# Expert tiles in three classes, eight early layer norm groups, 17 node tiles in the tail

**Profiler page.** The page is one execution under the profiler, slowest core; times in us unless marked ns, Lnnn a source line. Parts: engine busy times, 40 slices in busy tenths (PEclk is TensorE's granted clock), DMA queues, the critical chain, the costliest instruction groups (busy, mean ns, idle before and its releaser), DMA issues.

```text
span 2981.2 us, 35992 instructions
## 1 busy us (share of the span) xinstructions
PE 2730.3 (92%) x10988; PEld 1908.2 (64%) x10988; DVE 1296.6 (43%) x3101; ACT 394.6 (13%) x1028; POOL 1775.0 (60%) x1835
## 2 busy tenths in 40 slices
PE   3899687789999999899999999999999997999995
PEld 1468555556666666465655555544588886999994
DVE  6567534544455455434334443310154433343565
ACT  2510000000000000000000000000054332333442
POOL 5777777777777777777777777774023222332330
PEclk9999898899999999999999999999999997999997
DMA  9788656555655655556666554322376547888894
GB/s 288 151 276 294 224 179 199 175 176 166 205 195 179 210 184 189 193 169 192 182 195 183 172 155 134 93 80 87 121 229 179 162 145 209 255 247 248 289 304 158
DMA packets 487052, 571.85 MB, mean 192 GB/s; under 512 B 92503, under 2 KB 391133, under 8 KB 486574
## 3 DMA queue, kind: packets, MB, share of 16 engines
q1 hardware_dynamic: 233618, 367.07, 40.0%
q10 hardware_dynamic: 191148, 173.81, 18.1%
q0 software_dynamic: 62096, 28.66, 3.8%
HBM read 372.95 MB, written 200.56 MB: 192 GB/s over the span
## 4 chain that ended last, share of the span: by engine, by line
PE 87%; issue 5%; DVE 3%; DMA 2%; ACTq 1%; SPq 1%; DVEq 1%; POOL 0%; ACT 0%; POOLq 0%
PE row L1455 35%; PE row L1458 18%; PE col L1468 9%; PE col L1481 8%; PE row L1561 6%; PE col L1570 6%; PE row L1418 2%; PE eq L1552 1%; ACTq L766 1%; DMA adj<-zeros 1%; PE row L1510 1%; POOL slot_in L741 0%; DVE room L1140 0%; PE col L1592 0%; PE col L1411 0%
## 5 line engine op out<-in xcount | busy, mean ns | idle before, releaser
L731 POOL DMA_INDIRECT adj<-tot_all,idx_all x1612 | 1544.4, 958 | 512.1 <-issue 490.7
L1455 PE MATMUL row<-room 128*128 128x512 f32 x2352 | 1053.4, 609 | 109.6 <-issue 109.0
L1455 PEld LDWEIGHTS row<-room 128*128 128x128 f32 x2352 | 458.2, 196 | 679.7 <-issue 677.7
L1458 PE MATMUL row<-room 128*128 128x256 f32 x2450 | 539.8, 380 | 4.7 <-DMA room<-adj 4.7
L1458 PEld LDWEIGHTS row<-room 128*128 128x128 f32 x2450 | 467.5, 191 | 90.2 <-issue 28.5
L1140 DVE TENSOR_TENSOR room<-row,room 128x256 f32<-128x256 f32 x49 | 20.8, 424 | 962.0 <-PE row L1458 962.0
L747 POOL DMA_INDIRECT moe_out<-room x113 | 133.8, 1184 | 304.8 <-DVE room L1334 300.3
L741 POOL DMA_INDIRECT slot_in<-room,pos_t x98 | 95.4, 973 | 328.8 <-DVE pos_t L1241 306.2
L1481 PE MATMUL col<-room 128*128 128x256 f32 x1254 | 284.7, 384 | 0.7 <-DVE room L1140 0.7
L1468 PE MATMUL col<-room 128*128 128x256 f32 x1196 | 266.8, 381 | 15.8 <-DVE room L1140 15.8
L1150 DVE TENSOR_TENSOR G<-col,G 128x512 f32<-128x512 f32 x234 | 161.5, 690 | 271.0 <-PE col L1481 137.7
(11 more groups left out here) (194 smaller groups left out, 1602.7 us busy)
## 6 DMA issues: line engine op xcount, KB each, us to landing
room<-adj SPq DMA_DIRECT2D x422, 448.0 KB, 3.8
adj<-zeros ACTq DMA_DIRECT2D x45, 3136.0 KB, 14.0
room<-in_L_ffn_w SPq DMA_DIRECT2D x110, 512.0 KB, 5.0
adj<-tot_all,idx_all POOLq DMA_INDIRECT x1612
room<-adj SPq DMA_DIRECT2D x159, 128.0 KB, 2.3
room<-adj SPq DMA_DIRECT2D x45, 384.0 KB, 3.3
room<-slot_in SPq DMA_DIRECT2D x113, 129.0 KB, 4.1
room<-in_L_ffn_b SPq DMA_DIRECT2D x113, 128.0 KB, 4.6
```

The source lines that it names most:

```text
L731: pool.indirect_dma_start(adj[:, :], bass.IndirectOffsetOnAxis(ap=idx_all[:, col:col + 1], axis=0), tot_all[:, col:col + 1], None).then_in ...
L1455: last = pe.matmul(row_bank[w % 2][:, :].rearrange("p (h d) -> p h d", h=2), block_, yz(s), start=(s == 0), stop=(s == W - 1))
L1458: last = pe.matmul(row_bank[w % 2][:, D:2 * D], block_, yz(s)[:, 1, :], start=(s == 0), stop=(s == W - 1))
```

**Old kernel.**

| | before |
|---|---|
| median of 3 runs | 2982.89 us (2975.61 to 2986.1) |
| the profiled execution's own time | 2983.04 us |
| its span | 2981.2 us |
| PE busy | 2730.3 us, 92% |
| DVE busy | 1296.6 us, 43% |
| ACT busy | 394.6 us, 13% |
| POOL busy | 1775.0 us, 60% |
| chain that ended last: PE | 87% |
| mean DMA traffic over the span | 192 GB/s |

**Computes.**

```python
def gnn(x, edge_src, edge_dst, edge_val, W, bias):
    h, output = x, 0
    for k in range(2):
        h = segment_sum(edge_val[:, None] * h[edge_src], edge_dst)
        output = output + h @ W[k]
    return output + bias

def ffn(x, gate_w, gate_b, w1, b1, w2, b2, gamma, beta):
    topk_vals, topk_idx = top_k(x @ gate_w + gate_b, 2)        # 16 experts
    topk_w = softmax(topk_vals)
    expert_out = relu(x @ w1[e] + b1[e]) @ w2[e] + b2[e]       # 256 -> 512 -> 256
    y = x + sum(topk_w[..., None] * expert_out[topk_idx])
    return (y - mean(y)) / sqrt(var(y) + 1e-5) * gamma + beta

x = x + gnn(layernorm(x), ...)
x = x + ffn(layernorm(x), ...)
```

**Patch.** Two marks, at 9 and 17 pairs, replace the one at 13, so that the expert steps come in three classes. Four groups of four node tiles belong to the first mark and begin at steps 57, 63, 69 and 75; four belong to the second and begin at 89, 95, 101 and 107. The store of a group is issued by ScalarE six steps after the group's begin, the last one behind the loop. The tail takes the 17 tiles that are left, in groups of 4, 1, 6, 4 and 2; before it was 2, 4, 1, 6, 6, 4 and 2. The tables that turn expert counts into steps are 48 wide instead of 32.

```diff
-EARLY = 13
-EARLY_TILES = [v for a in ORDER[:EARLY] for v in windows_of(a)]
-LOW_END = max(v for v in EARLY_TILES if v < W // 2) + 1
-HIGH_START = min(v for v in EARLY_TILES if v > W // 2)
-assert sorted(EARLY_TILES) == list(range(LOW_END)) + list(range(HIGH_START, W))
-EARLY_TOKENS = sum(LASTR if v == W - 1 else P for v in EARLY_TILES)
-EARLY_STEPS = (2 * EARLY_TOKENS + X * (P - 1) + X) // P
+CUTS = (9, 17)
+KINDS = len(CUTS) + 1
+XB = KINDS * X
 EG = 4
-EGS = [(i, EG) for i in range(0, LOW_END, EG)] + [(i, EG) for i in range(HIGH_START, W - 1, EG)]
+
+
+def tiles_until(cut):
+
+    return [v for a in ORDER[:cut] for v in windows_of(a)]
+
+
+def steps_until(cut):
+
+    tokens = sum(LASTR if v == W - 1 else P for v in tiles_until(cut))
+    return (2 * tokens + X * (P - 1) + X) // P
+
+
+def plan_early():
+
+    pace, begins, groups, seen = 6, [], [], []
+    for cut in CUTS:
+        fresh = sorted(set(tiles_until(cut)) - set(seen) - {W - 1})
+        seen += fresh
+        assert len(fresh) % EG == 0
+        for n in range(0, len(fresh), EG):
+            i = fresh[n]
+            assert fresh[n:n + EG] == list(range(i, i + EG))
+            first = steps_until(cut) + XR
+            begins.append(max(first, begins[-1] + pace) if begins else first)
+            groups.append((i, EG, steps_until(cut)))
+    return begins, groups, seen
+
+
+EBS, EGS, SEEN = plan_early()
 NEG = len(EGS)
-assert LOW_END % EG == 0 and (W - 1 - HIGH_START) % EG == 0 and NEG % 2 == 0
-PACE = 6
-EG0 = EARLY_STEPS + 10
-assert EG0 - 1 - XR >= EARLY_STEPS and EG0 + PACE * NEG < STEPS
-
-SIZES = [2, 4, 6, 6, 4, 2]
+LOW_END = max(v for v in SEEN if v < W // 2) + 1
+HIGH_START = min(v for v in SEEN if v > W // 2)
+assert sorted(SEEN) == list(range(LOW_END)) + list(range(HIGH_START, W - 1))
+assert NEG % 2 == 0 and EBS[-1] + 5 < STEPS
+
+SIZES = [4, 6, 4, 2]
 FGS = [(LOW_END + sum(SIZES[:k]), n) for k, n in enumerate(SIZES)]
-FGS.insert(2, (W - 1, 1))
+FGS.insert(1, (W - 1, 1))
...
 def early_turn(s):
 
-    g, k = divmod(s - EG0, PACE)
-    return (g, k) if 0 <= g <= NEG else (-1, -1)
+    for g, at in enumerate(EBS):
+        if at <= s < at + 6:
+            return g, s - at
+    return -1, -1
...
-        X2 = 2 * X
-        tiles_T = used[0:X2, 0:P]
-        tiles_C = used[:, P:P + 2 * X2]
-        step_cmp = used[:, P + 2 * X2:P + 3 * X2]
-        step_lin = used[:, P + 3 * X2:P + 4 * X2]
-        step_exp = used[:, 4 * P + 2 * D + X:4 * P + 2 * D + X + X2]
+        SCRATCH = 4 * P + 2 * D + X
+        tiles_T = used[0:XB, 0:P]
+        tiles_C = used[:, P:P + 2 * XB]
+        step_cmp, step_lin, step_exp = (used[:, SCRATCH + k * XB:SCRATCH + (k + 1) * XB] for k in range(3))
+        assert P + 2 * XB <= 2 * P and SCRATCH + 3 * XB <= COLS
...
                 g, k = early_turn(s + 1)
                 if k == 0 and g < NEG:
-                    if g == 0:
-                        for u in range(4):
-                            sp.wait_ge(y_out[u], 16 * len(range(u, EARLY_STEPS, 4)))
+                    for u in range(4):
+                        sp.wait_ge(y_out[u], 16 * len(range(u, EGS[g][2], 4)))
                     wait(sp, early_summed, g - 1)
                     wait(sp, early_stored[g % 2], 16 * (g // 2))
...
+            def early_store(g):
+                act.wait_ge(out_ready, g + 1)
+                act.dma_start(rows_of(out, EGS[g][0], EG), e_a[g % 2]).then_inc(early_stored[g % 2], 16)
...
+                if s - 6 in EBS:
+                    early_store(EBS.index(s - 6))
                 g, k = early_turn(s)
-                if k == 0 and g > 0:
-                    act.wait_ge(out_ready, g)
-                    act.dma_start(rows_of(out, EGS[g - 1][0], EG), e_a[(g - 1) % 2]).then_inc(early_stored[(g - 1) % 2], 16)
...
+            for g, at in enumerate(EBS):
+                if at + 6 >= STEPS:
+                    early_store(g)
...
-            apart = diff_id[0:X2, 0:X2]
-            dve.tensor_scalar(class_m[:, 0:X2], apart, -float(X), None, ALU.is_le)
-            dve.tensor_scalar(class_m[:, X2:2 * X2], apart, 0.0, -float(P), ALU.is_equal, ALU.mult)
+            apart = diff_id[0:XB, 0:XB]
+            dve.tensor_scalar(class_m[:, 0:XB], apart, -float(X), None, ALU.is_le)
+            dve.tensor_scalar(class_m[:, XB:2 * XB], apart, 0.0, -float(P), ALU.is_equal, ALU.mult)
             dve.tensor_scalar(class_t[:, :], apart, 1.0 - X, float(P), ALU.is_equal, ALU.mult)
             dve.memset(bin_step[:], 1.0)
             dve.drain()
-            dve.scalar_tensor_tensor(out=class_m[:, 0:X2], in0=apart, scalar=0.0, in1=class_m[:, 0:X2], op0=ALU.is_le, op1=ALU.subtract)
-            dve.tensor_tensor(class_m[:, X2:2 * X2 - 1], class_m[:, X2:2 * X2 - 1], class_t[:, 0:X2 - 1], ALU.add)
-            dve.memset(bin_step[:, X - 1:X], 1.0 - X)
+            dve.scalar_tensor_tensor(out=class_m[:, 0:XB], in0=apart, scalar=0.0, in1=class_m[:, 0:XB], op0=ALU.is_le, op1=ALU.subtract)
+            dve.tensor_tensor(class_m[:, XB:2 * XB - 1], class_m[:, XB:2 * XB - 1], class_t[:, 0:XB - 1], ALU.add)
+            dve.memset(bin_step[:, 0:XB - X].rearrange("p (k e) -> p k e", e=X)[:, :, X - 1:X], 1.0 - X)
...
-                if i == EARLY:
-                    dve.tensor_copy(counts[:, 0:X], routed[i % 2][:, 0, :])
+                if i in CUTS:
+                    dve.tensor_copy(counts[:, CUTS.index(i) * X:(CUTS.index(i) + 1) * X], routed[i % 2][:, 0, :])
...
-            tiles_of(tiles_T[:, :], row_bank[1][0:X2, 0:P]).then_inc(tiles_ready, 1)
+            tiles_of(tiles_T[:, :], row_bank[1][0:XB, 0:P]).then_inc(tiles_ready, 1)
             dve.wait_ge(cumulated, 1)
-            dve.tensor_copy(tiles_C, row_bank[1][:, 2 * P:2 * P + 2 * X2])
+            dve.tensor_copy(tiles_C, row_bank[1][:, 2 * P:2 * P + 2 * XB])
             dve.drain()
-            dve.tensor_scalar(step_cmp, tiles_C[:, 0:X2], row_id[:], None, ALU.is_le)
+            dve.tensor_scalar(step_cmp, tiles_C[:, 0:XB], row_id[:], None, ALU.is_le)
             dve.drain()
-            dve.tensor_tensor(step_lin, step_cmp, tiles_C[:, X2:2 * X2], ALU.mult)
+            dve.tensor_tensor(step_lin, step_cmp, tiles_C[:, XB:2 * XB], ALU.mult)
             dve.tensor_tensor(step_exp, step_cmp, bin_step[:, :], ALU.mult)
...
-            pe.matmul(row_bank[1][0:1, 3 * P:3 * P + X], ones[:, 0:1], counts[:, X:X2], start=True, stop=True)
-            pe.matmul(row_bank[1][0:X2, 0:P], counts[:, :], ones[:], start=True, stop=True).then_inc(counted, 1)
+            pe.matmul(row_bank[1][0:1, 3 * P:3 * P + X], ones[:, 0:1], counts[:, XB - X:XB], start=True, stop=True)
+            pe.matmul(row_bank[1][0:XB, 0:P], counts[:, :], ones[:], start=True, stop=True).then_inc(counted, 1)
             pe.wait_ge(tiles_ready, 1)
-            pe.matmul(row_bank[1][:, 2 * P:2 * P + 2 * X2], tiles_T[:, :], class_m[:, :], start=True, stop=True).then_inc(cumulated, 1)
+            pe.matmul(row_bank[1][:, 2 * P:2 * P + 2 * XB], tiles_T[:, :], class_m[:, :], start=True, stop=True).then_inc(cumulated, 1)
```

More of the change, by code:

```diff
@@ L344, in build @@
         row_id = sb("row_id", [P, 1])
[L345 to L348, removed]
+        class_m = sb("class_m", [XB, 2 * XB])
+        class_t = sb("class_t", [XB, XB])
+        bin_step = sb("bin_step", [P, XB])
+        counts = sb("counts", [P, XB])
         slot_base = sb("slot_base", [P, X])
@@ L1214, in tok_choose @@
                     dve.drain()
-                target = counts[:, X:X2] if i == PAIRS - 1 else behind[:, 0, :]
+                target = counts[:, XB - X:XB] if i == PAIRS - 1 else behind[:, 0, :]
                 last = dve.tensor_tensor(target, before[:, n - 1, :], both[i % 2][:, n - 1, :], ALU.add)
```

**After the run.** The edit hardly moved the run time (-0.35%).

The changed kernel took 2971.98 us, the median of 10 runs (2968.37 to 2975.68), against 2983.21 us before in 10 runs. The ratio is 0.9965 with a 95% interval of 0.9957 to 0.9973, 8 to 13 us. A second measurement of the same two kernels on one chip gave 2973.81 us (11 runs) against 2982.24 us (15 runs), ratio 0.9972, interval 0.9963 to 0.9981. The gain is 8.4 to 11.2 us; 8.5 us was forecast, and both medians lie in the range.

The account below looks back on a forecast made before the run. The prediction took the expert stage as bound by TensorE. From 2982.9 us it took 7.8 (group of six) and 2 (opening group), added 1 (two more early groups) and 0.3 (wider planning): 2974.4 us, range 2967 to 2982.

Parts of the forecast that it names:

- The shorter tail: Behind the expert stage: 17 tiles left instead of 25, so the tail shrinks by 10 us, not by its share of tiles.
- A group of six tiles: In the tail, where VectorE works without a pause: the second group of six goes, saving its 7.8 us on VectorE.
- the other 6 of the 25 tiles lay in gaps: In the tail: these tiles lay in gaps, given as reason that the tail shrinks by 10 us only.
- The opening group of two: At the start of the tail: it goes, and the four tiles now loaded first are ready an estimated 2 us sooner.
- the 7.2 us: On VectorE before the change, from starting the opening group of two to the group of four; not all comes back.
- Two more early groups: In the expert stage: eight groups instead of six cost 1 us more, at half a microsecond each.
- SyncE's read-ahead: In the expert stage: it hides nearly all of SyncE's four waits for an early group's store, at most 6.8 us.
- forecast for the slower side: Expert stage: TensorE runs dry 4 us at each of four store waits, adding 16 us, ending at 2990; slower chance 0.07.
- The old six: The early groups already in the expert stage: they cost about 3 us, by TensorE's pace with and without them.
- The wider planning tables: In the planning operations: being wider, they cost 0.3 us more.

**Why the prediction was right, and the term in it that was too small.**

The change moves eight node tiles from the tail behind the expert stage into early groups inside it, and orders the expert steps in three classes for it.

**The shorter tail makes the gain.** Behind the last `down` matmul of the expert stage come the handover, up to TensorE's first matmul of the tail, and the tail, up to the end. With the tail cut to 17 tiles alone, in the kernel before, it took 2974.77 us (ratio 0.9967, 0.9955 to 0.9978) where the whole change took 2971.98 and 2973.81 us in two measurements (0.9965 and 0.9972). With the three classes and the earlier groups but the old tail, it took 2985.0 us (0.9998, 0.9989 to 1.0008). From the end of the last `down` matmul to the end of the span it was 61.7 us before, 50.0 us with the tail cut alone and 52.9 us in both traces of the changed kernel. A second trace of the old tail, with the three classes, has 59.7 us: there TensorE added up the group of four at a granted clock of 1.00 and not of 0.54. So the shorter tail is worth 9.7 to 11.7 us, where the prediction said 9.8.

**A group of six tiles is worth 7.8 us: right.** The prediction took the stretch from one group's first statistics to the next on VectorE. With that group alone left out the kernel took 7.5 us less by the medians (2976.57 against 2984.11 us) and 8.4 us by the ratio (0.9972, 0.9963 to 0.9982). The rule of proportion, 6 of 25 tiles of 55 us, would have said 13 us. (The prediction adds that "the other 6 of the 25 tiles lay in gaps". Only eight tiles leave the tail, and its sum holds all eight; the sentence changes nothing in it.)

**The opening group of two is worth 2 us: right in size, but given back.** Handover and tail together took 52.6 us with the six tiles left out and 50.0 us with the opening group gone as well, 2.6 us. The estimate was not worked out from rows, and the 7.2 us that it was taken from were 5.3 us in the trace with the faster clock, so that it comes close is in part luck. In the changed kernel handover and tail took 52.9 us, because of the next point.

**Two more early groups cost 1 us: this step missed.** The prediction priced them by what six groups did to TensorE's pace inside the stage, in one trace, and did not ask what the last one does behind it. It begins at step 107 of 113, so its multiply, its add and its store fall on the last two steps and on the landing of the last scatter. With this group left out the handover took 8.2 us; with it 11.6 us, and 11.8 us in a second trace. So the last group costs 3.4 to 3.6 us there, where the prediction had nothing. The trace shows how, in three pieces. First, VectorE does the group's multiply by gamma (L1350, 1.22 us) ahead of what the last step needs: its bias row (L1360, L1362) and its result (L1366). L1354 is the group's add. Timeline of VectorE, changed kernel:

```profile
2914.31 1.22 DVE L1350 TENSOR_TENSOR room<-room,tot_all 128x1024 f32<-128x1024 f32 x1
2915.44 0.42 DVE L1360 TENSOR_TENSOR room<-room 128x256 f32<-128x256 f32 x1
2915.94 0.51 DVE L1362 TENSOR_SCALAR room<-room 128x256 f32<-128x256 f32 x1
2916.59 0.48 DVE L1366 SCALAR_TENSOR_TENSOR room<-col,room 128x256 f32<-128x256 f32 x1
2917.17 1.23 DVE L1354 TENSOR_TENSOR room<-room,G 128x1024 f32<-128x1024 f32 x1
```

Second, the scatters on GpSimd that begin during these wide operations take 1.69 and 1.87 us where most others take 0.96 us. Timeline of GpSimd, changed kernel, the last three scatters:

```profile
2911.15 0.96 POOL L772 DMA_INDIRECT moe_out<-room  x1 [2.49 <-DVE room L1366]
2914.67 1.69 POOL L772 DMA_INDIRECT moe_out<-room  x1 [2.55 <-DVE room L1366]
2917.35 1.87 POOL L772 DMA_INDIRECT moe_out<-room  x1 [1.00 <-DVE room L1366]
```

and the last two in the kernel without early groups:

```profile
2914.67 0.96 POOL L772 DMA_INDIRECT moe_out<-room  x1 [2.56 <-DVE room L1366]
2916.64 0.96 POOL L772 DMA_INDIRECT moe_out<-room  x1 [1.01 <-DVE room L1366]
```

The first slow one ends at 2916.36, 0.83 us after VectorE's multiply ends (2914.31 + 1.22); the second ends at 2919.22, 0.82 us after its add (2917.17 + 1.23). As for the first piece, the last step's result is computed from 2916.59, 0.8 us behind the last matmul's end; in the kernel without early groups, whose last matmul ends at the same place, it is computed from 2915.88, 0.7 us earlier:

```profile
2915.88 0.48 DVE L1366 SCALAR_TENSOR_TENSOR room<-col,room 128x256 f32<-128x256 f32 x1 [0.73 <-PE col L1602]
```

As for the scatters, GpSimd is held until VectorE is done, and then needs most of its usual 0.96 us. In the whole expert stage of the changed kernel 24 scatters begin during such a 128x1024 operation with two inputs, and each ends 0.82 to 0.84 us behind it. In the kernel before one scatter begins ahead of such an operation, at 2827.07 against 2827.24, and takes 0.95 us: it is not held. The Trainium skill, page SBUF — State Buffer, section "SBUF: two separate sides", describes a port pair of VectorE and GpSimd that a VectorE operation with two SBUF inputs can take as an exclusive lock against a GpSimd operation that reads SBUF. The trace agrees, with the 0.82 and 0.83 us above: multiply and add each have two SBUF inputs.

Third, the group's store of 512 KB is issued at 2918.43, while the last scatter is under way. Chain of waits, changed kernel, from the last scatter to the first matmul of the tail:

```profile
2917.35 5.14 DMA moe_out<-room
2922.51 0.33 SPq L712
...
2922.89 4.42 DMA room<-moe_out
2927.36 1.22 PE row L1624 x2
```

and the same chain in the kernel without early groups:

```profile
2916.64 2.42 DMA moe_out<-room
2919.06 0.02 issue
2919.08 0.33 SPq L712
...
2919.46 4.59 DMA room<-moe_out
...
2924.10 1.22 PE row L1624 x2
```

From the start of its instruction to its landing the last scatter takes 5.14 us instead of 2.42 us, of which 0.91 us is GpSimd's own part (1.87 against 0.96). The scatter ahead of it, at 2914.67, was held on GpSimd too but met no store, and landed after 3.1 us, which is 2.4 us and the 0.73 us for which it was held (DMA issues of the changed kernel, 2914 to 2917):

```profile
moe_out<-room POOLq DMA_INDIRECT x1, 3.1
```

So the hold does not account for the remaining 1.8 us of the last one. The group's store fits them in time, but it was not taken away by itself. The load behind takes about the same, 4.42 and 4.59 us. With the 0.7 us of the first piece the handover is 3.2 us longer than without early groups (11.58 against 8.33 us).

**SyncE's read-ahead hides its waits: only in part.** SyncE loads the steps' slots some steps ahead, and the prediction took it that its waits for a store cost TensorE nearly nothing. Its forecast for the slower side was the opposite, 4 us lost at each of four waits, 16 us in all. The changed kernel lost almost nothing in its first trace (stage 427.7 us, 426.4 us with no early group at all) and 8.5 us in its second (435.0 us). On one chip, the eight groups together cost 6.6 us by the medians (2973.81 against 2967.26 us), where the prediction made it 3 + 1 = 4 us; by the ratios it is 5.7 us, and their intervals overlap (0.9963 to 0.9981, 0.9939 to 0.9966). The old six were priced by one favourable trace: the stage took 429.0 us there and 432.4 and 431.6 us in the two kernels that changed only what comes behind it, against 426.4 us without groups, so 2.6 to 6.0 us. The costliest place in the second trace is here (chain of waits):

```profile
2879.01 5.81 DMA moe_out<-room
...
2885.24 0.59 SPq L701
...
2887.14 5.82 DMA room<-slot_in
...
2893.01 0.44 PE eq L1584 x2
2893.44 0.43 issue
2893.87 3.22 PE col L1602 x8
2897.09 2.22 PE row L1593 x16
```

The chain names a scatter that lands at 2884.82, but SyncE waits for the store of the sixth group, which lands at the same moment: the program has it wait there for that store, and for no scatter of these last steps. The store is issued at 2876.78 (timeline of ScalarE) and takes 8.0 us to land (DMA issues, 2874 to 2877.5):

```profile
2876.78 0.38 ACTq L913 DMA_DIRECT2D out<-room  x1
...
out<-room ACTq DMA_DIRECT2D x1, 512.0 KB, 8.0
```

SyncE, held by it for 3.8 us, then first issues the two loads of the eighth group (L701) and only then the next step's slots, which take another 5.8 us. TensorE waits 1.9 us. The step behind the wait runs slowly: the eight `down` matmuls take 3.22 us where they took 1.73 us in the steps before. Windows of the same trace (PE, PEld, DVE, ACT, POOL, granted clock, DMA share, GB/s):

```profile
2890.00:2895.00 5.00, 2.69 (x17) 2.14 (x16) 0.68 (x2) 2.40 (x7) 0.96 (x1) 0.95 0.80 256
2895.00:2900.00 5.00, 5.00 (x26) 4.50 (x26) 2.46 (x4) 0.55 (x3) 1.40 (x1) 0.71 0.97 317
```

The mean granted clock is 0.71 from 2895 to 2900, so TensorE was at the lower of its two levels, 1.2 instead of 2.4 GHz, for part of it. With a wait of 1.9 us, 4.5 us are lost over two steps (6.42 + 5.50 us between the starts of `down`, less two of 3.73 us). This is what the forecast for the slower side described, at about its price of 4 us, but it came at one of the four waits for a store in this trace and at none in the first.

**The wider planning tables cost 0.3 us: too small to see in the time.** From the last gate matmul to the first `up` it took 21.82 us with the wide tables and the old tail and 21.84 us before; over all traces it was 21.8 to 23.2 us with the narrow tables and 21.8 to 23.4 us with the wide ones. The part of it that works on the tables, from the first matmul on the counts (L1570) to the first transpose of the step table (L1576), took 5.29, 5.69 and 5.29 us in the three traces with narrow tables and 5.43 to 5.78 us in the five with wide ones, 0.2 us more on average.

**The sum.** The forecast was -7.8 - 2 + 1 + 0.3 = -8.5 us. Behind the last `down` the traces give -9.7 to -11.7 us for the shorter tail (59.7 or 61.7 to 50.0) and +2.9 us for the last early group and the other differences at the handover (50.0 to 52.9), together -6.8 to -8.8 us. The measured gain is 8.4 and 11.2 us. That the forecast is so near to the first of them is in part luck: the cost was set too low by 1.6 us or more (1.3 against 2.9 us), and the gain of the shorter tail was set at the low end of what the traces show. The rest of the difference between the medians, up to 4.4 us, lies in stretches that vary between executions by more than that: the last gate matmul starts anywhere from 2463.7 to 2470.4, and the expert stage of one and the same program took 427.7 and 435.0 us. Whether the change shortens anything ahead of the tail stays open.

**What to carry to other kernels.**

Price the removal of work from a pipelined tail by the stretch from one group to the next on the engine that never pauses, and the opening group by what the following one waits for; by share, 8 of 25 tiles of a tail of 54.9 us, the forecast would have been 17.6 us where the shorter tail brought 9.7 to 11.7. When work is moved into an earlier stage, look not only at its cost per group inside but at where the last piece falls: one that ends with the stage lands on the handover, where nothing hides it. One trace of a stage that runs at the edge of its read-ahead tells its cost within some microseconds only; where a term of the sum is smaller than that, read several traces.

**What the runs showed of the hardware that was not expected.**

- A wide VectorE operation on data in SBUF (128x1024, two inputs, 1.2 us) holds up an indirect DMA's instruction on GpSimd that begins during it: 1.40 to 1.89 us instead of 0.96 us in 24 cases of the changed kernel, each ending 0.82 to 0.84 us after VectorE's.
- A short wait cost more than itself: 1.9 us without data, and the mean granted clock was 0.71 from 2895 to 2900 behind it, 4.5 us in all.
- The granted clock also differs where the same work runs. While the node tiles are finished, ahead of the expert stage, the trace of before falls 2.8 us behind that of the changed kernel between 2160 and 2200. Its windows from 2160 to 2170 and from 2180 to 2190 have a mean granted clock of 0.83, those of the changed kernel 1.00; 14 matmuls took 4.29 and 4.81 us in them instead of 3.27. TensorE waits 2.19 us ahead of the first of these in both.
